# Summing the eight-element read products of the even time steps with identity matmuls instead of a VectorE reduction, in a fused recurrent-attention and FFN kernel

## What was changed

The reads of the even steps are no longer summed by DVE. PE multiplies each of the nine slices of products (128 x 256, every ninth element of PQ) by the identity and accumulates them in a PSUM bank; ACT copies the 256 sums into R. PE does it after the third `gate_up` of the chunk and its `final_reads`, and ahead of the fourth `gate_up`; ACT does its copy after `sine`, ahead of `reads_square` and of the fourth `silu_gate` (in the last chunk too). DVE's reduction of the odd steps stays at m = 2; the one at m = 9 is gone; the inversion `reads_inv` moves from m = 12, ahead of `h_scale`, to m = 14 (in the last chunk it stays at m = 13). The semaphore that counted both reductions is split in two. The reductions of the last chunk's own reads, at the end of the kernel, stay on DVE.

```diff
+        RE = T_B[:, 64:64 + NM * LO]
...
             def reads_odd(ch):
                 pool.wait_ge(s["state"], NM * c + NM)
-                if past(2 * c):
-                    pool.wait_ge(s["rd_red"], 2 * c)
+                if past(c):
+                    pool.wait_ge(s["rd_red"], c)
                 reads_times(ch, 1, 0, NM, NM * p + 1)
...
             def reads_even(ch):
+                if past(c):
+                    pool.wait_ge(s["even_red"], c)
                 reads_times(ch, 0, 0, 1, state_slot(p, 0))
...
+            def copy_even(ch):
+                c = num(ch)
+                act.wait_ge(s["even_sum"], c + 1)
+                if past(6 * c):
+                    act.wait_ge(s["reads"], 6 * c)
+                a.activation(R[:, 0].rearrange("q m l -> q (m l)"), RE, ACT.Copy).then_inc(s["even_red"], 1)
+
             def reads_square(ch):
                 c = num(ch)
-                act.wait_ge(s["rd_red"], 2 * c + 2)
+                act.wait_ge(s["rd_red"], c + 1)
+                act.wait_ge(s["even_red"], c + 1)
...
                 silu_gate(ch, 2)
                 if has(c, 2):
                     sine(nxt2)
+                if has(c, -1):
+                    copy_even(prv)
                 if c == NC - 1:
                     silu_gate(ch, 3)
...
-                    ins.then_inc(s["rd_red"], 1)
+                    ins.then_inc(s["rd_red" if x else "even_red"], 1)
...
-                    if has(c, -1) and m in (2, 9):
-                        reads_reduce(prv, 1 if m == 2 else 0)
+                    if has(c, -1) and m == 2:
+                        reads_reduce(prv, 1)
...
                     if m == 12:
-                        if has(c, -1) and not end:
-                            reads_inv(prv)
                         h_scale(ch)
-                    if end and m == 13:
+                    if has(c, -1) and m == (13 if end else 14):
                         reads_inv(prv)
...
+            def sum_even(ch):
+
+                c = num(ch)
+                pe.wait_ge(s["reads"], 6 * c + 4)
+                pe.wait_ge(s["xqt"], min(c + 2, NC))
+                if past(c):
+                    pe.wait_ge(s["vsd"], c)
+                products = PQ[0].rearrange("q m l i -> q (m l) i")
+                for i in range(HD + 1):
+                    ins = mm(RE, ident[:, :], products[:, :, i], start=(i == 0), stop=(i == HD))
+                ins.then_inc(s["even_sum"], 1)
...
                     gate_up(ch, t)
                     if t == 2 and has(c, -2):
                         final_reads(prv2)
+                    if t == 2 and has(c, -1):
+                        sum_even(prv)
                 if has(c, -1):
                     reads_meansq(prv)
```

More of the change, by code:

```diff
@@ L156, in build @@
                  "rc_done sq_ready ss_ready st_ready ri_ready prepb cq_ready reads_early rotated prod pred delta outer decay state gs "
-                 "vprod vec vec_out kb vr_set reads rd_red rsq rms_sum rms_sd rms_inv vsq fin_m fin_v vsd vinv v2 sm outsum out_ready "
+                 "vprod vec vec_out kb vr_set reads rd_red even_sum even_red rsq rms_sum rms_sd rms_inv vsq fin_m fin_v vsd vinv v2 sm outsum out_ready "
                  "qxd xoff qxp hoff xq_tr xqt gu sg hmul qhd qhp ht_tr ht dn gl gg og gt").split()
@@ L504, in early_odd @@
                 pool.wait_ge(s["state"], NM * c + EARLY)
-                pool.wait_ge(s["rd_red"], 2 * c - 1)
+                pool.wait_ge(s["rd_red"], c)
                 reads_times(ch, 1, 0, EARLY, NM * p + 1, s["reads_early"])
```

## The program it belongs to

```python
def step(carry, x):                       # scanned over the 256 time steps
    vec, St = carry
    u, r, c, ca, sa, qt, kt, vt, at, bt = x
    vp = jnp.einsum('bpi,pij->bpj', vec.reshape(b, D // 2, 2), W_block)
    ...
    vec_new = u * rot + r * c
    pred = jnp.einsum('bhij,bhi->bhj', St, kt)
    delta = vt - pred
    S_new = at[..., None, None] * St + bt[..., None, None] * (kt[..., :, None] * delta[..., None, :])
    read = jnp.einsum('bhij,bhi->bhj', S_new, qt)
    return ((vec_new, S_new), (vec_new, read))
...
m = _rmsnorm(reads, rms_m_w).reshape(b, s, D)
vread = _rmsnorm(vec_states, rms_v_w)
gate = jax.nn.sigmoid(og_in)
return (jnp.concatenate([m, vread], axis=-1) @ W_out + b_out) * gate

# around it
xn = _layernorm(x)
s = attn(xn); g = _silu(ffn_fp4(xn))
x = x + s * g
```

## Where the time went without the edit

| | before |
|---|---|
| time, median of 3 runs | 566.08 us (563.90 to 566.58) |
| time of the profiled execution | 565.06 us |
| its span | 563.3 us |
| PE busy | 399.8 us (71%), 1543 matmuls |
| PE weight loads (PEld) | 260.9 us (46%) |
| DVE busy | 460.3 us (82%) |
| ACT busy | 282.8 us (50%) |
| POOL busy | 353.8 us (63%) |
| L1071, DVE reductions R<-PQ | 18, 38.9 us busy |

### Profiler output for the unedited kernel

The page is one execution under the profiler, slowest core; times in us unless marked ns, Lnnn a source line. Parts: engine busy times, 40 slices in busy tenths (PEclk is TensorE's granted clock), DMA queues, the critical chain, the costliest instruction groups (busy, mean ns, idle before and its releaser), DMA issues.

```text
span 563.3 us, 6410 instructions
## 1 busy us (share of the span) xinstructions
PE 399.8 (71%) x1543; PEld 260.9 (46%) x1543; DVE 460.3 (82%) x1747; ACT 282.8 (50%) x453; POOL 353.8 (63%) x282
## 2 busy tenths in 40 slices
PE   0789669639495899479965998489826972785195
PEld 0345345335354655355544565356524651465184
DVE  2702998999998979998999799999997999988501
ACT  1545462654257826684568438664736243325113
POOL 2250153889557947896598829891989398627220
PEclk9998869959686789878986789589968575556556
DMA  5139326491039402861177105910593020102221
GB/s 157 37 56 179 67 58 127 65 188 37 2 75 178 94 0 43 150 155 19 26 137 175 28 1 106 221 19 2 98 188 62 1 64 32 19 0 65 49 51 43
DMA packets 188377, 43.26 MB, mean 77 GB/s; under 512 B 171634, under 2 KB 186036, under 8 KB 188340
## 3 DMA queue, kind: packets, MB, share of 16 engines
q1 hardware_dynamic: 179988, 39.05, 35.4%
q10 hardware_dynamic: 8352, 3.80, 2.5%
HBM read 23.44 MB, written 19.40 MB: 76 GB/s over the span
## 4 chain that ended last, share of the span: by engine, by line
DVE 25%; PE 23%; POOL 16%; DMA 11%; issue 8%; ACT 4%; SPq 1%; POOLq 0%; DVEq 0%; ACTq 0%
DMA LB<-z_scratch 9%; PE PJ L1343 4%; PE GATE_B L1376 3%; DVE MP L1149 3%; DVE S L1171 3%; DVE D_B L1161 3%; DVE D_B L1154 3%; POOL PQ L475 2%; DMA reads_scratch<-RO 2%; PE UP_B L1403 2%; DVE VP L1112 2%; POOL HID L434 2%; PE PJ L1338 2%; DVE HID L1032 2%; DVE D_B L1119 2%
## 5 line engine op out<-in xcount | busy, mean ns | idle before, releaser
L1343 PE MATMUL PJ<-XNT,w_tap 128*128 128x464 f32 (+1 forms) x144 | 79.6, 648 | 0.0
L475 POOL TENSOR_TENSOR PQ<-S,Q 128x2048 f32<-128x2048 f32 (+4 forms) x25 | 74.2, 2983 | 8.4 <-DVE S L1179 8.4
L1171 DVE SCALAR_TENSOR_TENSOR S<-S,GA,D_B 128x64 f32<-128x64 f32 x256 | 59.3, 273 | 0.0
L1112 DVE TENSOR_TENSOR VP<-LB,D_B 128x48 f32<-128x48 f32 x256 | 57.9, 226 | 0.0
L1149 DVE TENSOR_TENSOR MP<-S,K_B 128x256 f32<-128x256 f32 x128 | 53.6, 419 | 4.1
L565 POOL TENSOR_TENSOR SM<-SM,GG 128x512 f32<-128x512 f32 x7 | 8.9, 1270 | 75.1 <-DVE SM L1091 75.1
L1161 DVE TENSOR_TENSOR D_B<-K_B,DT 128x256 f32<-128x256 f32 x128 | 54.2, 423 | 1.5
L1154 DVE TENSOR_REDUCE D_B<-MP 128x32 f32<-128x256 f32 x128 | 53.5, 418 | 0.0
L1119 DVE TENSOR_REDUCE D_B<-VP 128x16 f32<-128x48 f32 x256 | 51.9, 203 | 0.0
L1328 PE MATMUL PJ<-ident,XN 128*128 128x128 f32 x32 | 8.3, 412 | 58.8 <-ACT XN L672 58.8
L711 ACT ACTIVATE Z<-PJ,conv_bias 128x512 f32<-128x512 f32 (+1 forms) x24 | 16.4, 685 | 61.6 <-PE PJ L1343 61.6
(11 more groups left out here) (196 smaller groups left out, 1139.0 us busy)
## 6 DMA issues: line engine op xcount, KB each, us to landing
z_scratch<-Z SPq DMA_DIRECT2D x16, 768.0 KB, 7.3
LB<-z_scratch SPq DMA_DIRECT2D x16, 768.0 KB, 6.8
OC<-reads_scratch SPq DMA_DIRECT2D x16, 256.0 KB, 3.3
X<-hidden_in ACTq DMA_DIRECT2D x32, 64.0 KB, 2.0
reads_scratch<-VH SPq DMA_DIRECT2D x8, 256.0 KB, 3.9
reads_scratch<-RO SPq DMA_DIRECT2D x8, 256.0 KB, 2.7
XR<-hidden_in SPq DMA_DIRECT2D x32, 64.0 KB, 4.0
out_dram<-SM ACTq DMA_DIRECT2D x26, 64.0 KB, 2.5
```

Source lines behind the costliest of these rows:

```text
L475: g.tensor_tensor(PQ[x][:, m0:m1, :, 0:HD].rearrange("q m (h j) i -> q (m h) j i", j=HD), S[:, slot:slot + n].rearrange("q m h j i -> q (m ...
L1112: v.tensor_tensor(VP[:, :, :].rearrange("q (g e) f -> q g e f", e=2), LB[p][:, :, 3:6, t].rearrange("q (g e) f -> q g e f", e=2), bcast(VR ...
L1171: ins = v.scalar_tensor_tensor(S[:, new, hl].rearrange("q j i -> q (j i)"), S[:, slot, hl].rearrange("q j i -> q (j i)"), GA[p][:, hl, m:m ...
L1343: ins = mm(o[:, :, back:], w, XNT[p][:, :, 0:CT - back], start=False, stop=(j == TAPS - 2))
```

## Forecast, written ahead of the run

A loop through all engines, with the reload of LB, was taken to set the period. Five chunks give 18 us, the sixth about 2, the last 3: 23 us slower, 587 us, 8 in 10 between 571 and 601.

## Timing with the edit

Slower: a run takes 6.6% more time than it did.

| | before | after |
|---|---|---|
| time, median | 565.40 us (4 runs) | 602.71 us (4 runs) |
| span of the profiled execution | 563.3 us | 601.2 us |
| DVE busy | 460.3 us | 444.5 us |
| PE busy | 399.8 us | 439.9 us |
| reductions R<-PQ on DVE | 18 | 11 |

The ratio of the times is 1.066 (95% interval 1.060 to 1.072): the change made the kernel 37.3 us slower. DVE did lose its work, and the kernel did not become shorter by it. From the page of the kernel after: busy time of each engine, the 40 slices, and the costliest groups that matter here (busy us, mean ns | idle time before, and what ended it).

The account below looks back on a forecast made before the run.

Parts of the forecast that it names:

- the price of the products: On PE: nine 256-column float32 products at about 0.56 us each, 5.0 us a chunk, scaled from a 496-column product of 1.08 us.
- the other terms: Losses forecast by chunk: 18 us over five middle chunks, about 2 us in the sixth, 3 us in the last.
- More at the lower clock: On PE: the nine products would take more than 5.0 us at the lower clock; no size was given.
- The mechanism in the middle chunks: Fourth FFN product near 337.2 instead of 335.88, inversion about 8.5 us behind it, norm of the reads and reload 3.6 us later.
- The moved inversion: On VectorE: behind the hidden block's scale and two pair steps, the inversion comes near 345.6 instead of 336.31.
- this second path: On PE: its remaining projections in a middle chunk move by about 4 us too.
- The first chunk, the sixth and the last: Five chunks give 18 us, the sixth about 2, the last 3; the first had no separate term.
- the slack of 3 us that was deducted: Last chunk: the products cost about 6 us at a low clock, less some slack, leaving 3 us.
- The rival, 553 us: GpSimd's and PE's slack takes the later norm; seven removed 2.55 us reductions count, less the last chunk's give-back; faster 0.09.

## Looking back

### Why the prediction was wrong in size

The direction was right, the time was not: 587 us were forecast, in a range from 571 to 601, and 602.7 us were measured.

**The main cause.** The change takes 2.55 us a chunk off VectorE and puts nine identity products on PE, which take 8.39 to 8.42 us in each of seven chunks. With one product instead of nine, and nothing else changed, the kernel took 564.9 us instead of 602.7, against 565.1 us before. So the PE time of the eight other products is the whole loss; what the removed reductions won and what one product and the moved inversion cost cancel in that run. The products lie in a loop that has little room for them: PE's in-order program, its last projections, ScalarE's activations, the stores to HBM, the reload of the projections (LB), the squares and the inversion of the norms, which VectorE needs at m = 4 of the next chunk.

**The step that failed: the price of the products.** The prediction put the nine products at 5.0 us, from a 496-column product whose operand lies in runs of 31 neighbouring values (1.08 us for its two records), scaled by columns. The new operand takes one float32 of every nine, 36 bytes apart. With nine contiguous blocks of the same size the products took 4.05 us at full clock, with the strided ones 8.39 us, and the kernel took 578.4 us instead of 602.7. The contiguous kernel lies within the range that was forecast; the 24.3 us of the stride are more than the error of the forecast (602.7 - 587 = 15.7 us).

**A second error made the first look smaller.** With contiguous blocks the products took 5.2 us on the mean of the seven chunks, near the 5.0 us priced, and the kernel took 578.4 us, not 587: the other terms were together about 9 us too high. In that kernel the first reload came 3.1 us sooner than before the change, where the prediction had 3.6 us of loss; the next four periods grew by 2.5 us each instead of 3.6, the sixth chunk by 3.3 us and the last by 4.0 us.

**"More at the lower clock" missed too.** The strided products took 8.39 us at a granted clock of 1.00 and 8.42 us at 0.69. Only contiguous ones followed the clock: 4.05 us at 1.00, 5.86 us at 0.69, 6.07 us at 0.66.

**The mechanism in the middle chunks held, with a larger size.** The forecast was that the fourth FFN product comes later, the inversion behind it by about 8.5 us, and the norm of the reads, the reload and the next inversion by 3.6 us. Measured: the fourth FFN product 17.86 us behind the second instead of 13.94, the inversion 8.06 us behind it, and GpSimd's slack of 6.17 us between the inversion and the norm of the reads shrunk to 0.62, little more than the inversion itself (0.54). The net was 5.9 us in this period and 6.2 us on the mean of four, instead of 3.6; the missing 2.6 us are of the size of the 3.4 us by which the products were priced too low.

**The moved inversion mattered little.** The prediction laid its 3.6 us a chunk on the inversion of the norms, which now comes behind the scale of the hidden block and two pair steps. With only the inversion moved, in the kernel before, the time rose by 6.2 us, about 1 us a chunk. In the changed kernel, with the inversion put back to m = 12, the time fell only from 602.7 to 600.1 us, hardly clear of the noise: in a middle chunk GpSimd's wait of 8.40 us for the inversion became one of 1.65 us, followed by one of 5.08 us for RET, ScalarE's activation of PE's last projections. The prediction named this second path in one sentence (PE's remaining projections move "by about 4 us too") and gave it no part in the time; once the inversion is out of the way it is the one that binds.

**The first chunk, the sixth and the last.** The prediction had five chunks of 3.6 us, 2 us for the sixth and 3 us for the last. Measured: 0.2 us up to the first reload of the projections, 24.7 us in four periods, 5.9 us for the sixth, and 7.1 us for the last, where the wait of the fourth FFN product grew from 2.71 to 12.23 us. Of the 8.42 us of products there, 7.0 us came through up to the fourth FFN product (36.7 us behind GpSimd's first product of the chunk before, 43.7 us after): the slack of 3 us that was deducted was not there, at most 1.4 us.

**The rival, 553 us, did not happen.** It had only the removed reductions count. With one product left and the inversion at its old place the kernel took 562.7 us, 2.1 us less than the kernel before in the same set of runs (564.8), though VectorE was the busiest engine (82%) and had lost seven reductions (17.9 us at 2.55 us each). One product of about 1.1 us a chunk and ScalarE's copy were still in it; without them was not run. In the middle chunk 2.4 us saved ahead of the norm of the reads were mostly given back in the store of the reads, 6.54 us instead of 4.84, and the mean period was 59.3 us against 59.5. The Trainium skill, page "Perfetto Trace Analysis", section "Identifying the Most-Contended Engine", advises to optimise the engine of the highest occupancy first. Here the trace does not bear that out: that engine lost 15.8 us of work (460.3 to 444.5) and gained waits of 52.0 us for ScalarE's silu, before 13.3 us.

**A later place on PE cost more.** With the products behind the fourth gate and up products, so that VectorE's fourth FFN product no longer waits for them, VectorE's wait for the silu fell to 16.4 us, and the time rose to 617.1 us. In a middle chunk PE then idles 1.19 us for ScalarE between the products and the sum of squares that needs their result, and GpSimd's waits for the activation behind PE's last projections rose from 3.1 to 37.0 us in all. How the 14 us divide was not tested.

### What to carry to other kernels

Price a matmul by how its moving operand lies in SBUF, not only by its columns: here one float32 in 36 bytes doubled it at full clock (8.39 against 4.05 us). Before work is moved from a busy engine to one with idle time, look for the loop that sets the period, and see whether the other engine's place in it has room: PE was busy for 71% of the span before, and the products still lengthened it. A stand-in with only one of the nine products, and one with a contiguous operand, tell in one run each how much the new work costs and how much of that its layout does.

### What was not expected of the hardware

- Nine float32 products of 256 columns (18 records) took 8.39 to 8.42 us in all seven chunks with an operand of 36-byte stride, at granted clocks from 0.69 to 1.00, and with a contiguous one 4.05 us at 1.00, 5.86 us at 0.69 and 6.07 us at 0.66.
- In the kernel with the products behind the fourth gate and up, the granted clock in a middle chunk was 1.00 over the products themselves and 0.72, a mix of the 2.4 and the 1.2 GHz level, from 367.90 to 374.00 behind them, after PE had stood idle for 1.19 us (that the idle time caused it was not tested); the projections behind took 5.6 us from first to last instead of 4.0 us (their first started at 369.88 there, the next group at 375.52, against 353.64 and 357.61 in the changed kernel, where that stretch had a clock of 1.00).
